# Attention in software-pipelined slots: where one output product stands, which copies go ahead of the exponentials, and filler cut in quarters

## The chip, the cores and the metric

One Trainium2 chip, with one program on all 8 cores, two for each of the four sequences of the batch. Each core has TensorE (PE, with its weight loads shown as PEld), VectorE (DVE), ScalarE (ACT), GpSimd (POOL) and SyncE (SP); each engine works through its own queue in order and waits on semaphores of the others. The metric is the time of one execution on the device in microseconds, that of the slowest core.

## The reference

A transformer layer on `x` of shape (4, 2048, 2048): attention with 16 heads of 128 (causal), then a gated feed-forward with quantized weights, each behind a layer norm and added to its input.

```python
Q = (X @ Wq.T + bq).reshape(B, S, H, d_head) * scale
K = (X @ Wk.T + bk).reshape(B, S, H, d_head) * scale
V = (X @ Wv.T + bv).reshape(B, S, H, d_head)
scores = jnp.einsum('bqhd,bkhd->bhqk', Q, K)
scores = jnp.where(causal[None, None], scores, -jnp.inf)
attn = jax.nn.softmax(scores.astype(jnp.float32), axis=-1).astype(X.dtype)
out = jnp.einsum('bhqk,bkhd->bqhd', attn, V).reshape(B, S, D)
return out @ Wo.T + bo
...
x = x + attention(_layernorm(x))
x = x + ffn(_layernorm(x))      # silu(gate) * up, down; HID = 5632
```

## The kernel before

The two cores of a sequence have different roles. An even core (`ROLES[0]`) computes query tiles 0 to 8 of 128 rows and needs the first 9 key tiles. An odd core (`ROLES[1]`) computes query tiles 9 to 15 (in the code `j` from 0 to 6) and needs all 16 key tiles. Both then run the feed-forward for their own rows.

On a core the program has these stages: layer norm and transposes with the projections of head 0 (to about 129 us on core 7), attention (to 884), output projection and second layer norm (to 946 and a little more), feed-forward. The change is in the attention alone.

Attention runs in slots `k`. A head has `ns` slots: 3 on an even core, with 2, 3 and 4 query tiles (`qt`), and 7 on an odd one, with one query tile each, from the widest (16 key tiles, 2048 columns) to the narrowest (10 key tiles). Slot `k` of an odd core is thus in head `k // 7`; slots 91, 98 and 105 are the first ones of heads 13, 14 and 15. In a slot:

- TensorE: the scores of the slot into PSUM banks 0 to 3 (`pe_s`, L1076, with the mask as one more matmul, L1078), which must wait until the exponentials of the slot before have read these banks. Then the first part of filler, the transposes of the probabilities of the slot before (`pe_tr`, L1093, at most 8 blocks in a part, in bank 4), the second part of filler, the second part of the transposes, and the attention outputs due in this slot (`pe_av`, L1110, bank 5).
- VectorE: the row maxima (`dve_max`, L617), the copy of the first transposes from PSUM (`dve_copy_p`, L645), for each tile the reciprocal and the scaling (`dve_scale`, L626, L629), the copy of the second transposes.
- ScalarE: the exponentials with row sums (`act_exp`, L893), then the copies of the projections which ended in this slot (`act_proj`: K at L880, Q at L883, V at L886), then the copies of attention outputs (`act_av`, L901).

Filler is work that doesn't hang on the softmax: the K and Q projections of the next head, some V projections of later heads (`vshare` says how many in each head: 3 in heads 1 to 4 of an odd core, 4 in the others up to head 12, none in heads 13 and 14), and in the last head the first quarter of the output projection (L1051, 14 heads deep). A projection is 16 matmuls (L1034) into bank 6 or 7 in turn; a new one waits until the one two before it has been copied by ScalarE. It is cut in two units of 8, and `fill_b` spreads the units of a head evenly over its positions, two for each slot. In heads without V the last position is left empty.

`av_slot` says in which slot, counted from the head's first, the output of each group of query tiles (`groups`) is computed. The outputs of an even core's groups are three a head, those of an odd core's two.

A slot's chain is: scores, maximum, exponential, scores of the next slot. A second ring has TensorE only at its side: exponential, reciprocal, scaling, copy of the second transposes, next maximum, next exponential.

Of the kernel before, what the change touches and what calls it, by code (L numbers as in the profile page):

```python
# [29 lines left out]
class Role:  # L30
# [6 lines left out]
    qt: list  # L37
    groups: list
    av_slot: list
    vshare: list  # L40
    fa: list
    hw: int
    dparts: list

    def __post_init__(self):
        self.ns = len(self.qt)
        self.nslot = self.ns * H
        self.kp = self.nt * 128 // self.kw
        self.qp = self.no * 128 // self.qw
        self.own = self.no * 128  # L50
        self.all = self.nt * 128
        self.nb = self.own // self.hw
        self.nq = 2 * self.nb
        self.plain = [[(b, row) for b in range(self.nb) for row in range(2)],
                      [(b, row) for row in (1, 0) for b in range(self.nb)]]
        self.outs = ["P0", "P1"][:2 * (self.nb - 2)] + ["M4", "M3", "M1", "M6", "M7", "M5", "M2"]

        self.tb = [0]
        for k in range(self.nslot):
            self.tb.append(self.tb[-1] + len(self.qt[k % self.ns]))  # L60

        self.pb, self.part_end, self.tile_end, n = [0], {}, {}, 0
        for k in range(self.nslot):
            parts = self.t_parts(k)
            self.pb.append(self.pb[-1] + len(parts))
            for p, part in enumerate(parts):
                for j, _, _, _ in part:
                    n += 1
                    self.tile_end[(k // self.ns, j)] = n
                self.part_end[(k, p)] = n  # L70
        self.ncopy = n

        self.avn = {}
        for k in range(self.nslot + 2):
            for f in self.avs(k):
                self.avn[f] = len(self.avn)

        self.fb = self.fill_b()
        self.pj = {}
        for fs in self.fa:  # L80
            for f in fs:
                self.pj[f] = len(self.pj)
        for k in range(self.nslot + 2):
            for f in self.ends(k, 0) + self.ends(k, 1):
                if f[0] != "o":
                    self.pj[f] = len(self.pj)
        self.npj = len(self.pj)

        self.oseq = [(1, tt, 0) for tt in range(self.no)]
        for tt in range(self.no):  # L90
            self.oseq += [(2, tt, 0), (0, tt, OH)]
        self.oseq += [(3, tt, 0) for tt in range(self.no)]
# [19 lines left out]
            parts.append(part)  # L112
        return parts

    def avs(self, k):

        out = []
        for g, s in enumerate(self.av_slot):
            h, r = divmod(k - s, self.ns)
            if r == 0 and 0 <= h < H:  # L120
                out.append((h, g))
        return out

    def fill_b(self):

        out = [[[], []] for _ in range(self.nslot + 2)]
        vs = [("v", b, i) for b in range(1, 4) for i in range(self.nt)]
        for h in range(H):
            if h < H - 1:
                fs = [("k", h + 1, p) for p in range(self.kp)] + [("q", h + 1, p) for p in range(self.qp)]  # L130
                n = self.vshare[h]
                fs, vs = fs + vs[:n], vs[n:]

                npos = 2 * self.ns if n else 2 * self.ns - 1
            else:
                fs = [("o", 0, tt) for tt in range(self.no)]
                npos = 2 * self.ns + 3
            units = [(f, half) for f in fs for half in range(2)]
            for pos in range(npos):
                k = h * self.ns + pos // 2  # L140
                out[k][pos % 2] += units[pos * len(units) // npos:(pos + 1) * len(units) // npos]
        return out

    def mm_at(self, s, name):

        return (s - 2) * len(self.outs) + self.outs.index(name) + 1

    def ends(self, k, pos):

        return [f for f, half in self.fb[k][pos] if half]  # L150


ROLES = [
    Role(first=0, no=9, nt=9, kw=384, qw=384,
         qt=[[8, 6], [7, 5, 1], [4, 3, 2, 0]], groups=[[6, 7, 8], [3, 4, 5], [0, 1, 2]], av_slot=[3, 4, 4],
         vshare=[2, 2, 2, 2, 1, 3, 2, 2, 2, 3, 2, 2, 2, 0, 0],
         fa=[[], [("v", 0, 0), ("v", 0, 1)], [], [("v", 0, 2)], [("v", 0, 3)], [("v", 0, 4)],
             [("v", 0, 5), ("k", 0, 0)], [("v", 0, 6), ("k", 0, 1)],
             [("v", 0, 7), ("q", 0, 0), ("q", 0, 1), ("k", 0, 2), ("q", 0, 2), ("v", 0, 8)]],
         hw=384, dparts=[0, 8, 18, 31, 44]),  # L160
    Role(first=9, no=7, nt=16, kw=512, qw=448,
         qt=[[6], [5], [4], [3], [2], [1], [0]], groups=[[3, 4, 5, 6], [0, 1, 2]], av_slot=[7, 8],
         vshare=[4, 3, 3, 3, 3, 4, 4, 4, 4, 4, 4, 4, 4, 0, 0],
         fa=[[], [("v", 0, 0), ("v", 0, 1)], [], [("v", 0, 2)], [("v", 0, 3)], [("v", 0, 4)],
# [3 lines left out]
         hw=448, dparts=[0, 12, 22, 33, 44]),  # L168
]


# [40 lines left out]
def build_nc():  # L212
# [22 lines left out]
    with ExitStack() as ctx:  # L235
# [649 lines left out]
            else:  # L885
                a.activation(m.vt[h % 2][:, part * 512:(part + 1) * 512], src, AF.Identity).then_inc(pj_ev, 1)  # L886

        def act_exp(a, r, m, k):
            a.wait_ge(s_mx, r.tb[k + 1])
            c0 = 0  # L890
            for i, j in enumerate(r.qt[k % r.ns]):
                w = r.width(j)
                a.activation(m.pb[k % 2][:, c0:c0 + w], psf[:, c0:c0 + w], AF.Exp,  # L893
                             bias=neg_max(k, i), scale=1.0, accum_out=row_sum(k, i)).then_inc(s_ex, 1)
                c0 += w

        def act_av(a, r, m, h, g):
            a.wait_ge(av_mm, r.avn[(h, g)] + 1)
# [4 lines left out]
        def act_share(a, r, m):  # L903
# [10 lines left out]
                    act_proj(a, r, m, f)  # L914
            a.wait_ge(c_bv, 16)
            for k in range(r.nslot + 2):
                if k < r.nslot:
                    act_exp(a, r, m, k)
                for f in r.ends(k, 0) + r.ends(k, 1):
                    if f[0] != "o":  # L920
                        act_proj(a, r, m, f)
                for h, g in r.avs(k):
                    act_av(a, r, m, h, g)
            a.activation(sm(42), sm(40), AF.Sqrt, bias=sm(40))
            for tt in range(r.no):
# [63 lines left out]
                                     m.pb[i % 2][:, (half * 8 + c) * 128:(half * 8 + c + 1) * 128], IDT.ap())  # L989
                mm.then_inc(ln_tr, 1)  # L990

        def pe_proj_half(t, r, m, f, half):
            kind, h, part = f
            n = r.pj[f]
            if half == 0:
                if n >= 2:
                    t.wait_ge(pj_ev, n - 1)
                if kind == "k":
                    if part == 0:
                        t.wait_ge(wkl, 16 * (h + 1))  # L1000
                    if h == 0:
                        t.wait_ge(ln_ev, 2 * (part + 1) * r.kw // 128)
                elif kind == "q":
                    if part == 0:
                        t.wait_ge(wql, 16 * (h + 1))
                    if h == 0:
                        t.wait_ge(ln_ev, 2 * (r.first + -(-(part + 1) * r.qw // 128)))
                else:
                    if h == 0:
                        t.wait_ge(ln_ev, 2 * (part + 1))  # L1010
            pe_proj_chunks(t, r, m, f, 8 * half, 8 * half + 8)

        def pe_proj_chunks(t, r, m, f, ca, cb):
            kind, h, part = f
# [20 lines left out]
            if cb == NCH:  # L1035
                mm.then_inc(pj_mm, 1)

        def pe_o_part_half(t, r, m, tt, half):
            n = r.npj + tt
            if half == 0:  # L1040
                if tt == 0:
                    t.wait_ge(wol[0], 16)
                    t.wait_ge(av_ev, max(i for (h, _), i in r.avn.items() if h < OH) + 1)

                if tt < 2:
                    t.wait_ge(pj_ev, n - 1)
                else:
                    t.wait_ge(o_ev, tt - 1)
            for c in range(OH // 2 * half, OH // 2 * (half + 1)):
                c0 = c * r.own + tt * 128  # L1050
                mm = t.matmul(bank(6 + n % 2), m.at[:, c0:c0 + 128], m.wo[0][:, c * 512:(c + 1) * 512],  # L1051
                              start=(c == 0), stop=(c == OH - 1))
            if half:
                mm.then_inc(o_mm, 1)

        def pe_fill(t, r, m, units):
            for f, half in units:
                if f[0] == "o":
                    pe_o_part_half(t, r, m, f[2], half)
                else:  # L1060
                    pe_proj_half(t, r, m, f, half)

        def pe_s(t, r, m, k):
            h = k // r.ns
# [183 lines left out]
        def pe_share(t, r, m):  # L1248
# [11 lines left out]
            for i in range(2, r.nt):  # L1260
                pe_transpose_tile(t, m, i)
                for f in r.fa[i]:
                    pe_proj_half(t, r, m, f, 0)
                    pe_proj_half(t, r, m, f, 1)
            t.wait_ge(c_msk, 16)
            t.wait_ge(ln_ev, 2 * r.nt)
            for k in range(r.nslot + 2):
                if k < r.nslot:
                    pe_s(t, r, m, k)
                for part in range(2):  # L1270
                    pe_fill(t, r, m, r.fb[k][part])
                    if 1 <= k <= r.nslot and part < len(r.t_parts(k - 1)):
                        pe_tr(t, r, m, k - 1, part)
                for h, g in r.avs(k):
                    pe_av(t, r, m, h, g)
            t.wait_ge(av_ev, len(r.avn))
            t.wait_ge(s_ex, r.tb[r.nslot])
# [139 lines left out]
```

## Time and profile before

| | us |
|---|---|
| median of 3 runs | 1708.64 |
| lowest of them | 1707.43 |
| the profiled execution | 1709.04 |
| its span on the slowest core, 7 | 1707.5 |
| TensorE busy in it | 1652.4 (97%) |
| VectorE busy | 994.8 (58%) |
| ScalarE busy | 603.6 (35%) |

TensorE carries the time, so what one reads are its idle times and what ended each, by engine and line, and then in which stretch they lie.

### The profile page before, as it was taken

The page shows a single profiled execution, that of the slowest core. Times are in us where ns is not written, and L with a number is a line of the kernel's source. Part 1 is how long each engine was busy: PE and PEld are TensorE (multiplying, and loading weights), DVE is VectorE, ACT ScalarE, POOL GpSimd, SP SyncE. Part 2 cuts the span into 40 slices and gives each one's busy share as a digit, 9 for nine tenths or more (in the row PEclk, how much of TensorE's full clock was granted, in tenths as well). Part 3 has the DMA queues.
Part 4 walks back from the last instruction along what each step waited for, and adds up shares of the span by engine and source line. Part 5 has one row for each costly group of instructions (what it writes and reads, how often), then busy time and mean ns, then how long its engine had stood idle before and what let it go on. Part 6 is the DMA issues. An engine that isn't in the chain of part 4 may idle for free.

```text
span 1707.5 us, 25940 instructions; the slowest of 8 cores (1697.9 to 1707.5 us)
## 1 busy us (share of the span) xinstructions
PE 1652.4 (97%) x9504; PEld 850.3 (50%) x9504; DVE 994.8 (58%) x1391; ACT 603.6 (35%) x702; POOL 112.7 (7%) x165
## 2 busy tenths in 40 slices
PE   2999999999999999999889999999999999999998
PEld 1554555555555555555444545555555554444444
DVE  4745555555555555556745678888888886133211
ACT  1544343443344433334320435555555553000000
POOL 0000000000000000000042000000011000000000
PEclk8999999999999999999999999999999999999999
DMA  9625111031111401041383665555555565997810
GB/s 230 195 63 98 19 20 26 15 73 26 25 26 26 75 13 26 13 74 26 93 209 77 219 107 99 99 99 99 99 99 99 99 99 87 177 194 173 189 51 32
DMA packets 39347, 152.37 MB, mean 89 GB/s; under 512 B 4912, under 2 KB 4912, under 8 KB 33712
## 3 DMA queue, kind: packets, MB, share of 16 engines
q0 software_dynamic: 22608, 103.29, 35.2%
q1 hardware_dynamic: 16608, 47.33, 8.5%
q8 instruction: 83, 1.36, 0.3%
q14 instruction: 48, 0.39, 0.1%
HBM read 239.21 MB, written 14.68 MB: 149 GB/s over the span
## 4 chain that ended last, share of the span: by engine, by line
PE 92%; DVE 3%; issue 2%; DMA 2%; ACT 1%; DVEq 0%; POOL 0%; ACTq 0%; SPq 0%; POOLq 0%
PE PS L1034 30%; PE PS L1201 26%; PE PS L1243 16%; PE PS L1110 5%; PE PS L1134 4%; PE PS L1076 4%; PE PS L1093 4%; DVE SM L617 2%; PE PS L1166 1%; DMA AR<-wvp 1%; PE PS L988 1%; PE PS L1051 1%; ACT AR L893 1%; DMA AR<-x 0%; PE PS L1078 0%
## 5 line engine op out<-in xcount | busy, mean ns | idle before, releaser
L1034 PE MATMUL PS<-AR 128*128 128x512 bf16 (+1 forms) x2560 | 581.0, 377 | 7.4 <-ACT AR L872 7.4
L1201 PE MATMUL PS<-AR 128*128 128x448 bf16 x2352 | 445.2, 352 | 1.5 <-DVE AR L838 1.2
L1034 PEld LDWEIGHTS PS<-AR 128*128 128x128 bf16 x2560 | 242.9, 99 | 257.5 <-issue 16.1
L1201 PEld LDWEIGHTS PS<-AR 128*128 128x128 bf16 x2352 | 230.0, 98 | 216.7 <-issue 2.3
L893 ACT ACTIVATE AR<-PS,SM 128x2048 bf16<-128x2048 f32 (+6 forms) x112 | 184.5, 1648 | 311.1 <-DVE SM L617 311.1
L1243 PE MATMUL PS<-AR 128*128 128x512 bf16 x1232 | 266.1, 379 | 0.0
L617 DVE TENSOR_REDUCE SM<-PS 128x1 f32<-128x2048 f32 (+6 forms) x112 | 211.7, 1890 | 89.6 <-PE PS L1078 85.8
L645 DVE COPY AR<-PS 128x1024 bf16<-128x1024 bf16 x224 | 132.1, 590 | 161.9 <-PE PS L1093 161.4
L1243 PEld LDWEIGHTS PS<-AR 128*128 128x128 bf16 x1232 | 120.5, 98 | 145.3
L943 ACT ACTIVATE AR<-AR,SM 128x2048 bf16<-128x2048 bf16 x82 | 159.2, 1991 | 0.0
L1093 PEld LDWEIGHTS PS<-IDT,AR 128*128 128x128 bf16 x1456 | 99.7, 98 | 58.3 <-issue 11.0
L1093 PE MATMUL PS<-IDT,AR 128*128 128x128 bf16 x1456 | 118.3, 219 | 7.5 <-DVE AR L645 7.5
L948 ACT ACTIVATE AR<-PS 128x448 f32<-128x448 f32 x84 | 45.7, 544 | 213.2 <-PE PS L1201 212.0
L1076 PE MATMUL PS<-AR 128*128 128x512 bf16 (+3 forms) x400 | 97.0, 360 | 7.0 <-ACT AR L893 5.4
L780 DVE TENSOR_TENSOR PS<-PS,AR 128x512 f32<-128x512 f32 x28 | 19.5, 698 | 142.3 <-PE PS L1243 142.3
L1110 PE MATMUL PS<-AR 128*128 128x512 bf16 (+1 forms) x448 | 84.0, 339 | 0.5 <-issue 0.2
L629 DVE TENSOR_SCALAR AR<-AR,SM 128x2048 bf16<-128x2048 bf16 (+6 forms) x112 | 73.2, 653 | 13.1 <-DVE SM L626 1.4
L1134 PE MATMUL PS<-AR 128*128 128x512 bf16 x350 | 76.4, 379 | 1.1 <-ACT AR L901 1.1
L886 ACT ACTIVATE AR<-PS 128x512 bf16<-128x512 f32 x64 | 38.1, 595 | 81.9 <-PE PS L1034 81.9
L1110 PEld LDWEIGHTS PS<-AR 128*128 128x128 bf16 x448 | 42.4, 98 | 37.1 <-issue 0.9
L626 DVE RECIPROCAL SM<-SM 128x1 f32<-128x1 f32 x112 | 18.0, 160 | 72.5 <-ACT AR L893 72.5
L1134 PEld LDWEIGHTS PS<-AR 128*128 128x128 bf16 x350 | 34.0, 98 | 41.4 <-issue 1.3
(70 smaller groups left out, 1090.9 us busy)
## 6 DMA issues: line engine op xcount, KB each, us to landing
AR<-wgp POOLq DMA_DIRECT2D x44, 512.0 KB, 6.6
AR<-wup POOLq DMA_DIRECT2D x44, 512.0 KB, 6.9
AR<-x SPq DMA_DIRECT2D x16, 1024.0 KB, 6.4
AR<-wdp POOLq DMA_DIRECT2D x8, 1408.0 KB, 33.3
AR<-wvp POOLq DMA_DIRECT2D x16, 512.0 KB, 9.4
AR<-wkp POOLq DMA_DIRECT2D x16, 512.0 KB, 5.1
AR<-wqp POOLq DMA_DIRECT2D x16, 512.0 KB, 5.3
AR<-wop POOLq DMA_DIRECT2D x4, 2048.0 KB, 13.8
```

The costliest lines, as they stand in the source:

```text
L617: v.reduce_max(neg_max(k, i), psf[:, c0:c0 + r.width(j)], axis=AX.X, negate=True).then_inc(s_mx, 1)
L629: v.tensor_scalar_mul(p, p, row_rcp(k, i)).then_inc(s_sc, 1)
L645: v.tensor_copy(dst, src).then_inc(p_ev, 1)
L893: a.activation(m.pb[k % 2][:, c0:c0 + w], psf[:, c0:c0 + w], AF.Exp, bias=neg_max(k, i), scale=1.0, accum_out=row_sum(k, i)).then_inc(s_ex, 1)
L943: a.activation(w, w, AF.Identity, bias=sm(41)).then_inc(wr_cv[row], 1)
L1034: mm = t.matmul(out, lhs, rhs, start=(c == 0), stop=(c == NCH - 1))
L1076: t.matmul(psf[:, a0:a1], q, m.kb[h % 2][:, a0 - c0:a1 - c0], start=True, stop=a1 < c1)
L1093: mm = t.transpose(bank16(4)[:, col * 128:(col + 1) * 128], m.pb[k % 2][:, c0 + kt * 128:c0 + (kt + 1) * 128], IDT.ap())
L1110: mm = t.matmul(bank(5)[:, q0:gw], m.vt[h // 4 % 2][:, v0:v0 + 128], m.pt[g][:, kt * gw + q0:(kt + 1) * gw], start=(kt == 0), stop=(kt == ...
L1134: mm = t.matmul(bank(o_bank(n)), m.at[:, c0:c0 + 128], m.wo[dm][:, c * 512:(c + 1) * 512], start=(c == c1), stop=(c == NCH - 1))
L1201: mm = t.matmul(ring(j)[:, 0:r.hw], w[:, c * 128:(c + 1) * 128], h[:, c, :], start=(c == 0), stop=(c == 7))
L1243: mm = t.matmul(ring(j), m.a[k][:, tt * 128:(tt + 1) * 128], m.wd[dm % 2][p][:, (k - k0) * 512:(k - k0 + 1) * 512], start=(k == 0), stop=( ...
```

## The change

Three things. First, each group of attention outputs is now late or not (`av_late`): late ones stay at the end of the slot; the middle group of the even cores (query tiles 3 to 5) comes directly behind the scores, on TensorE and first on ScalarE. Second, ScalarE copies a K, Q or V projection ahead of the slot's exponentials if it ends within the first 8 filler matmuls of the slot (`first_ends`); others which end in the first part are copied behind the first exponential (`between`), which on an odd core, with one exponential in a slot, is where they were. Third, a projection is cut in `cut` pieces: 2 on even cores as before, 4 on odd ones, so that `fill_b` deals in fours (in the output projection of 14 matmuls, in threes and fours).

```diff
-            if r == 0 and 0 <= h < H:
+            if r == 0 and 0 <= h < H and self.av_late[g] == late:
...
-            units = [(f, half) for f in fs for half in range(2)]
+            units = [(f, piece) for f in fs for piece in range(self.cut)]
...
+    def first_ends(self, k):
+        out, n = [], 0
+        for f, piece in self.fb[k][0]:
+            n += NCH // self.cut
+            if piece == self.cut - 1 and n <= 8 and f[0] != "o":
+                out.append(f)
+        return out
...
+         av_late=[True, False, True],
...
+         hw=384, dparts=[0, 8, 18, 31, 44], cut=2),
...
+         av_late=[True, True],
...
+         hw=448, dparts=[0, 12, 22, 33, 44], cut=4),
...
-        def act_exp(a, r, m, k):
+        def act_exp(a, r, m, k, between):
...
+                if i == 0:
+                    for f in between:
+                        act_proj(a, r, m, f)
...
             for k in range(r.nslot + 2):
+                for h, g in r.avs(k, False):
+                    act_av(a, r, m, h, g)
+                early = r.first_ends(k)
+                middle = [f for f in r.ends(k, 0) if f[0] != "o" and f not in early]
+                for f in early:
+                    act_proj(a, r, m, f)
                 if k < r.nslot:
-                    act_exp(a, r, m, k)
-                for f in r.ends(k, 0) + r.ends(k, 1):
-                    if f[0] != "o":
-                        act_proj(a, r, m, f)
-                for h, g in r.avs(k):
+                    act_exp(a, r, m, k, middle)
+                for f in ([] if k < r.nslot else middle) + [f for f in r.ends(k, 1) if f[0] != "o"]:
+                    act_proj(a, r, m, f)
+                for h, g in r.avs(k, True):
                     act_av(a, r, m, h, g)
...
-            pe_proj_chunks(t, r, m, f, 8 * half, 8 * half + 8)
+            pe_proj_chunks(t, r, m, f, NCH * piece // r.cut, NCH * (piece + 1) // r.cut)
...
-            for c in range(OH // 2 * half, OH // 2 * (half + 1)):
+            for c in range(OH * piece // r.cut, OH * (piece + 1) // r.cut):
...
                 if k < r.nslot:
                     pe_s(t, r, m, k)
+                for h, g in r.avs(k, False):
+                    pe_av(t, r, m, h, g)
                 for part in range(2):
                     pe_fill(t, r, m, r.fb[k][part])
                     if 1 <= k <= r.nslot and part < len(r.t_parts(k - 1)):
                         pe_tr(t, r, m, k - 1, part)
-                for h, g in r.avs(k):
+                for h, g in r.avs(k, True):
                     pe_av(t, r, m, h, g)
```

In the changed file the lines of these engines have other numbers: scores L1097 and mask L1099, projections L1055, output projection L1072, transposes L1114, attention outputs L1131; on ScalarE K, Q, V at L893, L896, L899, exponential L906, output copy L917.

TensorE of an odd core in slot 91 (first of head 13), from its scores to its attention output. Before:

```order
L1076 MATMUL PS<-AR 128x512 x4
L1078 MATMUL PS<-MSK,IDT 128x128
L1093 MATMUL PS<-IDT,AR 128x128 x8
L1034 MATMUL PS<-AR 128x512 x8
L1093 MATMUL PS<-IDT,AR 128x128 x2
L1110 MATMUL PS<-AR 128x512 x13
```

and now:

```order
L1097 MATMUL PS<-AR 128x512 x4
L1099 MATMUL PS<-MSK,IDT 128x128
L1055 MATMUL PS<-AR 128x512 x4
L1114 MATMUL PS<-IDT,AR 128x128 x8
L1055 MATMUL PS<-AR 128x512 x8
L1114 MATMUL PS<-IDT,AR 128x128 x2
L1131 MATMUL PS<-AR 128x512 x13
```

Four matmuls of the K projection stand ahead of the first transposes, where none stood; slot 94 has four fewer.

ScalarE of an odd core in slots 95 to 98: exponentials (of 1536, 1408, 1280 and 2048 columns) and the copies of a K and two Q projections. Before:

```order
L893 ACTIVATE AR,SM<-PS,SM 128x1536
L880 ACTIVATE AR<-PS,BKS 128x512
L893 ACTIVATE AR,SM<-PS,SM 128x1408
L883 ACTIVATE AR<-PS,BQS 128x448
L893 ACTIVATE AR,SM<-PS,SM 128x1280
L883 ACTIVATE AR<-PS,BQS 128x448
L893 ACTIVATE AR,SM<-PS,SM 128x2048
```

and now:

```order
L893 ACTIVATE AR<-PS,BKS 128x512
L906 ACTIVATE AR,SM<-PS,SM 128x1536
L896 ACTIVATE AR<-PS,BQS 128x448
L906 ACTIVATE AR,SM<-PS,SM 128x1408
L896 ACTIVATE AR<-PS,BQS 128x448
L906 ACTIVATE AR,SM<-PS,SM 128x1280
L906 ACTIVATE AR,SM<-PS,SM 128x2048
```

Each copy has moved from behind its slot's exponential to ahead of it.

## Rows read from the trace of the kernel before

**Rows 1.** Spans and granted clock of the cores.

```profile
core 3: 1700.8 us, clock 0.997
...
core 6: 1699.3 us, clock 0.998
core 7: 1707.5 us, clock 0.994
```

**Rows 2.** Waits of TensorE on core 7 (total, times, longest).

```profile
PE PS L1093 <- DVE AR L645: 7.5, 7, 1.4
...
PE PS L1076 <- ACT AR L893: 5.4, 6, 2.5
...
PE PS L1076 <- ACT AR L883: 1.3, 2, 0.7
```

**Rows 3.** The same on core 0.

```profile
PE PS L1034 <- ACT AR L880: 15.9, 11, 1.5
PE PS L1110 <- ACT AR L901: 13.2, 16, 0.8
```

**Rows 4.** Busy time by stretches, core 7: stretch, length, PE, PEld, DVE, ACT, POOL, clock, DMA.

```profile
129.00:150.00 21.00, 18.48 (x100) 8.82 (x99) 9.57 (x9) 8.93 (x11) 2.64 (x5) 0.92 0.76 145
150.00:750.00 600.00, 600.00 (x3834) 321.65 (x3833) 336.16 (x442) 238.24 (x324) 18.60 (x34) 1.00 0.18 31
750.00:884.00 134.00, 120.35 (x796) 64.96 (x794) 84.08 (x116) 49.68 (x65) 10.89 (x9) 0.99 0.42 103
```

**Rows 5.** Timeline of core 7, slots 0 and 1: start, length, instruction, idle before.

```profile
130.27 3.62 PE L1034 MATMUL PS<-AR 128*128 128x512 bf16 x16
...
136.41 1.15 PE L1076 MATMUL PS<-AR 128*128 128x512 bf16 x4 [2.52 <-ACT AR L893]
...
137.46 5.11 PE L1034 MATMUL PS<-AR 128*128 128x512 bf16 x16
```

**Rows 6.** Timeline of core 1, slot 1.

```profile
133.99 0.97 PE L1076 MATMUL PS<-AR 128*128 128x512 bf16 x4 [2.52 <-ACT AR L893]
...
134.85 3.62 PE L1034 MATMUL PS<-AR 128*128 128x512 bf16 x16
```

**Rows 7.** Timeline of core 7, end of slot 11.

```profile
208.33 1.54 ACT L893 ACTIVATE AR<-PS,SM 128x1536 bf16<-128x1536 f32 x1 [2.27 <-DVE SM L617]
...
209.68 0.44 PE L1093 MATMUL PS<-IDT,AR 128*128 128x128 bf16 x5
...
210.10 0.75 PE L1076 MATMUL PS<-AR 128*128 128x512 bf16 x3
```

**Rows 8.** Timeline of core 7, slot 98.

```profile
792.82 2.29 DVE L617 TENSOR_REDUCE SM<-PS 128x1 f32<-128x2048 f32 x1 [0.67 <-PE PS L1078]
792.99 1.89 PE L1034 MATMUL PS<-AR 128*128 128x512 bf16 x8
795.02 0.68 DVE L645 COPY AR<-PS 128x1024 bf16<-128x1024 bf16 x1
...
795.85 0.27 PE L1093 MATMUL PS<-IDT,AR 128*128 128x128 bf16 x2 [0.97 <-DVE AR L645]
```

**Rows 9.** Timeline of core 7, slot 97 and the starts behind it.

```profile
787.49 1.68 PE L1034 MATMUL PS<-AR 128*128 128x448 bf16 x8
...
789.54 1.33 ACT L893 ACTIVATE AR<-PS,SM 128x1280 bf16<-128x1280 f32 x1 [2.26 <-DVE SM L617]
...
791.63 1.02 PE L1076 MATMUL PS<-AR 128*128 128x512 bf16 x4 [0.67 <-ACT AR L883]
...
796.27 3.29 PE L1110 MATMUL PS<-AR 128*128 128x512 bf16 x16
```

**Rows 10.** Timeline of core 7, slots 106, 107 and 111.

```profile
842.41 1.86 ACT L893 ACTIVATE AR<-PS,SM 128x1920 bf16<-128x1920 f32 x1 [2.44 <-DVE SM L617]
...
845.59 0.92 PE L1076 MATMUL PS<-AR 128*128 128x512 bf16 x4
...
867.22 2.90 PE L1051 MATMUL PS<-AR 128*128 128x512 bf16 x7
```

More of the change, by code:

```diff
@@ L39 @@
     av_slot: list
+    av_late: list
     vshare: list
@@ L43 @@
     dparts: list
+    cut: int
     def __post_init__(self):
@@ L74, in __post_init__ @@
         for k in range(self.nslot + 2):
-            for f in self.avs(k):
+            for f in self.avs(k, False) + self.avs(k, True):
                 self.avn[f] = len(self.avn)
@@ L113, in t_parts, with avs @@
         return parts
-    def avs(self, k):
+    def avs(self, k, late):
         out = []
@@ L146, in mm_at @@
         return (s - 2) * len(self.outs) + self.outs.index(name) + 1
+    def first_ends(self, k):
[5 more added lines that the diff above has]
+        return out
     def ends(self, k, pos):
-        return [f for f, half in self.fb[k][pos] if half]
+        return [f for f, piece in self.fb[k][pos] if piece == self.cut - 1]
 ROLES = [
@@ L159 @@
              [("v", 0, 7), ("q", 0, 0), ("q", 0, 1), ("k", 0, 2), ("q", 0, 2), ("v", 0, 8)]],
-         hw=384, dparts=[0, 8, 18, 31, 44]),
+         hw=384, dparts=[0, 8, 18, 31, 44], cut=2),
     Role(first=9, no=7, nt=16, kw=512, qw=448,
          qt=[[6], [5], [4], [3], [2], [1], [0]], groups=[[3, 4, 5, 6], [0, 1, 2]], av_slot=[7, 8],
+         av_late=[True, True],
          vshare=[4, 3, 3, 3, 3, 4, 4, 4, 4, 4, 4, 4, 4, 0, 0],
@@ L167 @@
              [("v", 0, 14), ("k", 0, 3), ("q", 0, 1), ("v", 0, 15)]],
-         hw=448, dparts=[0, 12, 22, 33, 44]),
+         hw=448, dparts=[0, 12, 22, 33, 44], cut=4),
 ]
@@ L990, in pe_transpose_tile, with pe_proj_piece @@
                 mm.then_inc(ln_tr, 1)
-        def pe_proj_half(t, r, m, f, half):
+        def pe_proj_piece(t, r, m, f, piece):
             kind, h, part = f
             n = r.pj[f]
-            if half == 0:
+            if piece == 0:
                 if n >= 2:
@@ L1036, in pe_proj_chunks, with pe_o_part_piece @@
                 mm.then_inc(pj_mm, 1)
-        def pe_o_part_half(t, r, m, tt, half):
+        def pe_o_part_piece(t, r, m, tt, piece):
             n = r.npj + tt
-            if half == 0:
+            if piece == 0:
                 if tt == 0:
@@ L1052, in pe_o_part_half @@
                               start=(c == 0), stop=(c == OH - 1))
-            if half:
+            if piece == r.cut - 1:
                 mm.then_inc(o_mm, 1)
         def pe_fill(t, r, m, units):
-            for f, half in units:
+            for f, piece in units:
                 if f[0] == "o":
-                    pe_o_part_half(t, r, m, f[2], half)
+                    pe_o_part_piece(t, r, m, f[2], piece)
                 else:
-                    pe_proj_half(t, r, m, f, half)
+                    pe_proj_piece(t, r, m, f, piece)
         def pe_s(t, r, m, k):
@@ L1262, in pe_share @@
                 for f in r.fa[i]:
-                    pe_proj_half(t, r, m, f, 0)
-                    pe_proj_half(t, r, m, f, 1)
+                    for piece in range(r.cut):
+                        pe_proj_piece(t, r, m, f, piece)
             t.wait_ge(c_msk, 16)
```

## The prediction

> **What bounds the kernel now.** I read the cores first. The time is that of the slowest core, and all four odd cores end behind all four even ones: 1700.8 to 1707.5 us against 1699.3 us at most [rows 1]. So what the change does on the even cores counts only if it makes them some 8 us slower, and what it does on the odd ones counts in full. Core 7 is the slowest; its profiled execution took 1709.04 us, 1.54 us more than its span of 1707.5, and 0.40 us more than the median of 1708.64.
>
> Next the waits of TensorE by what it waited for, on both kinds of core. On core 0 the two large ones are 15.9 us for projection copies of ScalarE (L880, 11 times) and 13.2 us for output copies (L901, 16 times) [rows 3]. Those are what the reordering on even cores addresses, and they lie on cores that are not the last. On core 7 no projection waits for a copy at all: it has 7.5 us of transposes waiting for VectorE's copy L645 (7 times), 5.4 us of scores waiting for the exponential (6 times) and 1.3 us of scores waiting for the copy of Q, L883 (2 times) [rows 2].
>
> Then where these lie. The busy time of TensorE by stretches of core 7 is 18.48 of 21 us from 129 to 150, 600.00 of 600 from 150 to 750, and 120.35 of 134 from 750 to 884 [rows 4]. Twelve and more of the sixteen heads leave no gap. All there is to win is 2.5 us behind the first scores, 13.6 us in the last three heads, and what the half clock costs. The change removes no arithmetic: on an odd core each head has the same number of filler matmuls as before, in the same head. It can gain only where it moves matmuls out of a slot that TensorE fills into one where TensorE waits, within one head.
>
> **The change, term by term (odd cores).** A 512-column matmul costs 0.216 us in a row of its kind: 16 of them take 3.62 us, with a last one of about 0.38 [rows 6].
>
> Slot 0. TensorE does 16 filler matmuls, then waits 2.52 us for the first exponential [rows 5]. With quarters it gets 20: (20 - 16) x 0.216 = 0.87 us of work goes into the wait, and the matmuls are missing later in slots that are full. Gain 0.87; the wait that stays is 1.65 us.
>
> Heads 1 to 4 have nine projections each. Slot 11 (and its like in the next three heads) has only 16 matmuls of 448 columns: its last transposes start at 209.68 and are through at about 209.96 (five of 0.055), the exponential ends at 209.87, and the next scores start at 210.10 [rows 7], so 0.14 us are lost. After, the leanest slot has 20 matmuls. Gain 4 x 0.14 = 0.56.
>
> Slots 91, 98 and 105, the first of the last three heads. The first filler position is empty, so after 8 transposes and 8 matmuls TensorE waits 0.97 us for the copy L645, which comes behind a row maximum of 2.29 us on VectorE [rows 8]. With quarters, 4 matmuls go ahead of the first transposes (3 in slot 105). TensorE then arrives 0.87 us later at the same wait, for VectorE's two steps are where they were: the maximum starts at 792.82, the copy ends at 795.70, the transposes start at 795.85 in either case. The wait is filled, not shortened. It would pay if the four matmuls came from a full slot; they come from slots 94 and 101. There the period is set by a ring through ScalarE and VectorE (exponential, reciprocal, scaling, copy L645, next maximum, next exponential), as the missing slack shows: around slots 94 to 97 every score waits for an exponential or a copy. Gain nothing there. The second transposes may run on into the attention output without a fresh start, which cost 0.31 us (two transposes at 795.85 are through at 795.96, the output starts at 796.27 [rows 8, 9]). I take half of it, 0.15 for each of three heads: 0.45 (between 0 and 0.93).
>
> The copy ahead of the exponential. Where a projection ends within the first 8 filler matmuls, ScalarE now copies it before it exponentiates. In slot 97, the matmuls start at 787.49 and end at 789.17; a copy of 0.62 us would then end near 789.87, and the exponential, which began at 789.54, would begin near 789.80: 0.25 late. By the same sum slots 95 and 96 lose about 0.16 and 0.07. Against these 0.48 us stands that the next head's scores no longer wait for that copy: they started at 791.63, 0.76 us behind the exponential's end (789.54 + 1.33), and elsewhere they start 0.23 behind one [rows 7, 9]; that gives back 0.53. Net zero (0.05 for each of two heads). What is late next is the same exponential.
>
> In heads 0 to 12 the odd cores get 26 such copies with 8 matmuls ahead of them. Each may push the exponential by 0.25 us or less. They are priced at nothing because the leanest slot after has 20 matmuls, 4 x 0.19 to 0.22 = 0.8 us more than the slot of rows 7 in which TensorE was only 0.14 us short. If that cover were gone they would cost 26 x 0.25 = 6.5 us.
>
> The last head fills with the first output projection, 14 matmuls a tile, now in parts of 3 or 4. By slots 105 to 111 the filler was 7, 14, 7, 14, 14, 7, 14 and becomes 10, 11, 10, 14, 11, 10, 14, and 35 left behind the last scores become 32 (21 and 18 behind slot 111 itself). Slot 106 is full: its exponential ends at 844.27 and the next scores start only at 845.59 [rows 10]. Three matmuls fewer: gain 0.65 (0.23 behind the exponential would allow 844.5). Slots 107 and 110 take three more each into waits, slot 109 gives three from the ring, and the tail has three fewer: gain 0.65 there, if TensorE and not the last scaling sets it. Between 0 and 0.65.
>
> Sum on an odd core: 0.87 + 0.56 + 0.45 + 0.65 + 0.65 = 3.2 us.
>
> **The clock.** Behind the 2.52 us wait the 16 filler matmuls took 5.11 us on core 7, at half the clock (1.2 GHz; the mean granted in the stretch is 0.92 [rows 4]), and 3.62 us on core 1 after the same wait [rows 5, 6]: 1.49 us, on three of the four odd cores. A second drop, on core 7 alone, came after the last scores, where 7 matmuls took 2.90 us [rows 10] for 1.67 at the full clock; with the transposes behind it, about 1.7 us. Both follow waits which the change makes shorter. Whether they go can't be read; I take half of the first, 0.75 us.
>
> The Trainium skill, "TensorE: Matmul & The Clock Gate", section "What's actually happening", says that the gate samples activity on a time base of its own, so that one kernel meets different numbers of slow matmuls from run to run. Core 1 against core 7 agrees.
>
> Forecast: 1709.04 - 3.2 - 0.75 = 1705.1 for an execution like the profiled one, and 1704.7 from the median of 1708.64.
>
> **The even cores.** Attention output of the middle group moves from the end of the slot to directly behind the scores, and the short K copy ahead of the exponentials. If both waits of rows 3 go, the even cores end up to 15.9 + 13.2 = 29 us earlier, near 1670. Behind the output, ScalarE has its copy first in the slot, ahead of exponentials that have to wait for the maxima anyway. The metric doesn't see any of it.
>
> **The rivals.** (a) Both drops of the clock go with the waits: 3.2 + 1.49 + 1.7 = 6.4 us, 1702.2. For it: waits of 1.0 us between them (rows 8) left no drop. Against: 1.65 us of the first wait stay. (b) The ring takes everything back: VectorE and ScalarE set the last three heads and a drop of the clock moves in somewhere: 1708.6. For it: most of the 13.6 us of waits from 750 on [rows 4] are in the ring. Against: term one lies outside it. (c) Slower: the 26 copies ahead of the exponentials. Place: slots of heads 0 to 12. Price 6.5 us, so 1708.6 - 3.2 + 6.5 = 1711.9. It decides as soon as TensorE's work in a slot exceeds maximum plus copy plus exponential by less than 0.25 us; by rows 7 there are about 0.7. (d) Splitting the filler finer makes TensorE hop between banks more often (936 rows in its order for 908), each hop a moment of idleness, and the clock falls in heads where it never did: one drop of 1.49 us in each of 16 heads, 24 us, 1729. Against: 600 us with four and more hops a slot and a clock of 1.00 [rows 4].
> The Trainium skill, same page, section "A second HAM failure mode: psum-queue depth-cycling", describes such a kernel, whose cycling through PSUM banks made the clock swing. The rows of this case don't show it.
> (e) The change does what it says, but for the wrong cores: that is inside (b), the odd part being worth nothing.
>
> **Chances.** Forecast (1703 to 1707) 0.52; (a) or somewhat more (1699.5 to 1703) 0.20; (b) (1707 to 1709.5) 0.18; (c) 0.06; (d) 0.01; something larger than I see, to either side, 0.03. The range 1699.5 to 1709.5 takes in the first three and the bounds of the terms (0.87, the first alone, to 3.7, with the whole of the third, and 0 to 3.2 of the clock beside them). A measurement of this kernel tells about 2%, 34 us, from no change; no case but the last reaches that: faster 0.01, same 0.97, slower 0.02.
>
> **What would show it.** In the changed profile, on an odd core: the wait behind the first scores 1.6 to 1.7 us instead of 2.52; 100% busy from 150 to 750 still; the waits for L645 smaller in sum than 7.5 us but the first slots of heads 13 and 14 no shorter; no wait of scores for the copy of Q; TensorE's 512-column run after the first wait at either 3.6 or 5.1 us. On an even core: both waits of rows 3 nearly gone and a span near 1670. The prediction is wrong if the gap from 150 to 750 opens (c, d), if the last three heads get shorter by more than 2 us (then the ring did not hold), or if an even core is the slowest.

## The result, and the profile after

Executions in which one die ran at a lower clock are left out of all times and ratios here and below, which puts the median of the kernel before at 1708.50 us instead of 1708.64. The changed kernel takes 1702.32 us (median of 7 runs, 1701.42 to 1703.81); the ratio is 0.9965, 95% interval 0.9954 to 0.9977. That is 6.2 us less by the medians, well below 2% but clear of zero. The forecast was 1704.7, the range 1699.5 to 1709.5.

The spans of the changed kernel's cores, to be set beside [rows 1]:

```profile
core 0: 1666.5 us, clock 0.999
core 1: 1696.6 us, clock 1.000
...
core 3: 1702.2 us, clock 0.996
core 4: 1668.4 us, clock 0.997
core 5: 1701.2 us, clock 0.999
core 6: 1666.2 us, clock 0.996
core 7: 1698.4 us, clock 0.999
```

The even cores are 30 to 33 us faster and end 28 us ahead of any odd one, so nothing of that is in the time. Their two great waits [rows 3] are all but gone. Waits of TensorE on core 0:

```profile
PE PS L1131 <- ACT AR L917: 0.8, 1, 0.8
PE PS L1055 <- ACT AR L893: 0.6, 1, 0.6
```

Core 3 is now the slowest, where core 7 was. No core is bound to be last: in the seven executions of the changed kernel it was core 1, 3 or 5. In the profiles the first score starts anywhere between 124 and 130 us, on core 3 at 130.15; what spreads these starts was not varied. To compare kernels without that, I take the odd cores from the start of their first score matmul to the start of TensorE's last matmul in the program (called "first score to end" below), and cut that at the starts of the slots' scores. For the profiled executions, in us:

| core 3, from first score | before | changed |
|---|---|---|
| head 0 | 47.88 | 45.33 |
| heads 1 to 4 | 183.06 | 182.15 |
| heads 5 to 12 | 391.93 | 391.93 |
| head 13 | 39.42 | 39.48 |
| head 14 | 39.61 | 39.39 |
| head 15 and tail, to the output projection | 50.93 | 50.20 |
| all the rest | 819.01 | 818.91 |
| sum | 1571.8 | 1567.4 |

All four odd cores of the changed kernel agree within 0.05 us. Those of the kernel before don't: 1570.0 (core 1), 1571.8, 1571.9 and 1573.4 us (core 7). They differ by steps of about 1.7 us, one for each drop of the clock: core 1 has none, cores 3 and 5 one, core 7 two. So 2.6 us (1570.0 - 1567.4) come from the work's order, and the rest from the clock.

The start of attention on core 3 of the changed kernel, timeline:

```profile
137.21 0.97 PE L1097 MATMUL PS<-AR 128*128 128x512 bf16 x4 [1.66 <-ACT AR L906]
...
138.07 2.75 PE L1055 MATMUL PS<-AR 128*128 128x512 bf16 x12
```

The wait is 1.66 us for the 2.52 of [rows 5], and behind it 12 matmuls take 2.75 us, full clock. The busy time of the stretches, against [rows 4]:

```profile
129.00:150.00 21.00, 19.34 (x112) 9.53 (x110) 10.95 (x12) 9.60 (x12) 2.64 (x5) 1.00 0.81 149
150.00:745.00 595.00, 595.00 (x3809) 319.43 (x3808) 335.16 (x438) 236.93 (x319) 18.74 (x34) 1.00 0.18 31
745.00:884.00 139.00, 126.90 (x837) 67.35 (x835) 86.65 (x121) 53.05 (x68) 16.16 (x12) 1.00 0.45 107
```

The granted clock is 1.00 in the first stretch (it was 0.92), TensorE is still busy throughout from 150 us, and 12.1 us of idleness remain at the end. What waits there has changed places, as [rows 2] against these of core 3 show:

```profile
PE PS L1097 <- ACT AR L906: 7.2, 11, 1.7
PE PS L1114 <- DVE AR L658: 4.5, 7, 1.0
```

Transposes wait 3.0 us less for VectorE's copy; scores wait 1.8 us more for exponentials, in 11 places for 6, though the first of these waits is 0.86 shorter. No score waits for the copy of Q.

### The profile page after: what moved, and what is told of

Its sections match the earlier page's. It is cut to its first block, busy times and chain, and to the rows that moved or that the text cites. A ratio compares the mean times of both kernels' runs of the same rounds, so it can differ in the third digit from the quotient of the medians.

```text
span 1702.2 us, 25940 instructions; the slowest of 8 cores (1666.2 to 1702.2 us)
## 1 busy us (share of the span) xinstructions
PE 1648.7 (97%) x9504; PEld 848.6 (50%) x9504; DVE 996.7 (59%) x1391; ACT 605.4 (36%) x702; POOL 112.9 (7%) x165
## 4 chain that ended last, share of the span: by engine, by line
PE 93%; DVE 2%; ACT 2%; DMA 2%; issue 1%; POOL 0%; DVEq 0%; ACTq 0%; SPq 0%; POOLq 0%
PE PS L1055 31%; PE PS L1222 26%; PE PS L1264 16%; PE PS L1131 5%; PE PS L1097 5%; PE PS L1155 4%; PE PS L1114 4%; PE PS L1187 1%; ACT AR L906 1%; DMA AR<-wvp 1%; DVE SM L630 1%; PE PS L1009 1%; DMA AR<-x 0%; PE PS L1099 0%; PE PS L1072 0%
## 5 line engine op out<-in xcount | busy, mean ns | idle before, releaser
L1055 PE MATMUL PS<-AR 128*128 128x512 bf16 (+1 forms) x2560 | 579.7, 376 | 7.6 <-ACT AR L885 7.6
L1055 PEld LDWEIGHTS PS<-AR 128*128 128x128 bf16 x2560 | 242.3, 98 | 255.9 <-issue 13.9
L1222 PEld LDWEIGHTS PS<-AR 128*128 128x128 bf16 x2352 | 230.0, 98 | 216.7 <-issue 2.3
L906 ACT ACTIVATE AR<-PS,SM 128x2048 bf16<-128x2048 f32 (+6 forms) x112 | 184.3, 1646 | 175.5 <-DVE SM L630 175.5
L1264 PEld LDWEIGHTS PS<-AR 128*128 128x128 bf16 x1232 | 120.6, 98 | 145.3
L1114 PEld LDWEIGHTS PS<-IDT,AR 128*128 128x128 bf16 x1456 | 99.1, 98 | 57.5 <-issue 11.1
L1114 PE MATMUL PS<-IDT,AR 128*128 128x128 bf16 x1456 | 117.8, 219 | 4.9 <-DVE AR L658 4.5
L1097 PE MATMUL PS<-AR 128*128 128x512 bf16 (+3 forms) x400 | 96.9, 360 | 7.4 <-ACT AR L906 7.2
L899 ACT ACTIVATE AR<-PS 128x512 bf16<-128x512 f32 x64 | 38.2, 597 | 130.2 <-PE PS L1055 130.2
L1131 PE MATMUL PS<-AR 128*128 128x512 bf16 (+1 forms) x448 | 84.0, 339 | 0.3
L893 ACT ACTIVATE AR<-PS,BKS 128x512 bf16<-128x512 f32 x64 | 43.7, 684 | 62.6 <-PE PS L1055 62.6
L1131 PEld LDWEIGHTS PS<-AR 128*128 128x128 bf16 x448 | 42.4, 98 | 36.9 <-issue 0.7
```

The source lines that it names most:

```text
L1055: mm = t.matmul(out, lhs, rhs, start=(c == 0), stop=(c == NCH - 1))
L1097: t.matmul(psf[:, a0:a1], q, m.kb[h % 2][:, a0 - c0:a1 - c0], start=True, stop=a1 < c1)
L1114: mm = t.transpose(bank16(4)[:, col * 128:(col + 1) * 128], m.pb[k % 2][:, c0 + kt * 128:c0 + (kt + 1) * 128], IDT.ap())
L1131: mm = t.matmul(bank(5)[:, q0:gw], m.vt[h // 4 % 2][:, v0:v0 + 128], m.pt[g][:, kt * gw + q0:(kt + 1) * gw], start=(kt == 0), stop=(kt == ...
L1222: mm = t.matmul(ring(j)[:, 0:r.hw], w[:, c * 128:(c + 1) * 128], h[:, c, :], start=(c == 0), stop=(c == 7))
L1264: mm = t.matmul(ring(j), m.a[k][:, tt * 128:(tt + 1) * 128], m.wd[dm % 2][p][:, (k - k0) * 512:(k - k0 + 1) * 512], start=(k == 0), stop=( ...
```

## Experiments

All ran on eight cores with the kernel before beside them (median 1708.12 us beside the first four, 1708.09 beside the others). The diffs are against the changed kernel. "First score to end" is of the odd cores in the profiled execution.

**The even cores' part alone.** On odd cores pieces of 8 and no early copy:

```diff
-            if piece == self.cut - 1 and n <= 8 and f[0] != "o":
+            if not self.first and piece == self.cut - 1 and n <= 8 and f[0] != "o":
-         hw=448, dparts=[0, 12, 22, 33, 44], cut=4),
+         hw=448, dparts=[0, 12, 22, 33, 44], cut=2),
```

> Only the even cores' part of the change: middle output behind the scores, early and between copies on even cores; on odd cores the engines' order is that of the kernel before (pieces of 8, no early copies). Theory: the even cores end near 1667 us as in the changed kernel and the time stays at that of before, 1708 to 1709 us, since an odd core is last. From first score to end an odd core takes 1570.0 us, as core 1 before, plus 1.7 for each drop of the clock. Rival, that even cores slow the odd ones through shared memory or power: the odd cores' 1570.0 gets shorter by some of the 2.6 us that the whole change gave, or the drop of the clock behind the first scores is gone with the 2.52 us wait still there.

Ratio 0.9997 (0.9987 to 1.0007), median 1707.35 us. Core 3 ends at 1706.2 us and core 0 at 1668.3. The even part is worth nothing to the time. The odd cores' stretches are those of the kernel before to 0.03 us where no drop of the clock falls, but this time all four have both drops, so 1573.4 to 1573.5 us each. The place behind the first scores on core 3:

```profile
135.15 1.59 PE L1097 MATMUL PS<-AR 128*128 128x512 bf16 x4 [2.52 <-ACT AR L906]
...
136.65 4.67 PE L1055 MATMUL PS<-AR 128*128 128x512 bf16 x16
```

and the one behind the last scores:

```profile
864.34 0.38 PE L1114 MATMUL PS<-IDT,AR 128*128 128x128 bf16 x4 [1.35 <-DVE AR L658]
...
866.07 3.19 PE L1072 MATMUL PS<-AR 128*128 128x512 bf16 x7
```

16 matmuls in 4.67 us instead of 3.62, 7 in 3.19 instead of 1.67. The second drop is thus not a peculiarity of core 7: the same odd program has it on one core in one execution and on four in another.

**Quarters without early copies on the odd cores.** Even cores as changed:

```diff
-            if piece == self.cut - 1 and n <= 8 and f[0] != "o":
+            if not self.first and piece == self.cut - 1 and n <= 8 and f[0] != "o":
```

> The changed kernel without early copies on the odd cores: quarters there, each projection copied behind the exponential; even cores as changed. Theory (ring of ScalarE and VectorE; the early copies neither help nor hurt in sum): from first score to end 1567.4 us on an odd core, within 0.3, no drop of the clock behind the first scores; slots 95 and 96 shorter by 0.16 and 0.08 us, and slot 98's scores late behind the copy of Q again; time 1702 to 1703. Rival: the quarters need the early copies, because a projection then starts while the one two before it is uncopied: waits of the projections for ScalarE's copies appear between 150 and 745 us and the 1567.4 grows by over 1 us.

Ratio 0.9981 (0.9971 to 0.9990); first score to end 1570.3 us on three cores and 1570.0 on the fourth, without a drop. The rival was right, though slots 95 and 96 did get shorter as the theory had it (4.88 and 4.54 us). Head 0 takes 45.63 us (changed: 45.33) and heads 5 to 12 394.34 (391.93): 0.30 us in each of nine heads. Slot 37 of core 3 shows it:

```profile
374.81 2.75 PE L1055 MATMUL PS<-AR 128*128 128x512 bf16 x12
377.20 1.75 ACT L906 ACTIVATE AR<-PS,SM 128x1792 bf16<-128x1792 f32 x1 [2.36 <-DVE SM L630]
...
377.85 2.95 PE L1055 MATMUL PS<-AR 128*128 128x512 bf16 x12
...
378.94 0.68 ACT L893 ACTIVATE AR<-PS,BKS 128x512 bf16<-128x512 f32 x1
```

and the same slot of the changed kernel:

```profile
376.10 2.75 PE L1055 MATMUL PS<-AR 128*128 128x512 bf16 x12
...
377.22 0.69 ACT L893 ACTIVATE AR<-PS,BKS 128x512 bf16<-128x512 f32 x1 [1.09 <-PE PS L1055]
378.49 1.75 ACT L906 ACTIVATE AR<-PS,SM 128x1792 bf16<-128x1792 f32 x1 [0.58 <-DVE SM L630]
...
379.13 2.65 PE L1055 MATMUL PS<-AR 128*128 128x512 bf16 x12
```

The third K projection ends after four matmuls of the slot, the fourth takes the next 8 and, behind the transposes, 8 more; then the first Q projection wants the third's bank. If that is copied behind the exponential, the copy ends at 379.62 us, where the projection was due at 379.58 (377.85 + 8 x 0.216); with the signal it starts 0.30 us late, and the second run of 12 takes 2.95 us instead of 2.65. With pieces of 8 the first Q projection began only in slot 38. The early copy comes 3.0 us sooner in the slot (1.12 us behind the start of the first 12 matmuls instead of 4.13) and costs nothing here, since ScalarE then waits 0.58 us for the maximum anyway.

This run also shows the clock's share by itself. Its odd cores take as long as core 1 before (1570.3 against 1570.0 us), so the order earns nothing, but no core drops its clock, and the median is 1704.49 us, 3.6 us below the kernel before (by the interval of the ratio, 1.7 to 5.0). The early copies then bring the other 2.9 us (1570.3 - 1567.4).

**Early copies without quarters on the odd cores.**

```diff
-         hw=448, dparts=[0, 12, 22, 33, 44], cut=4),
+         hw=448, dparts=[0, 12, 22, 33, 44], cut=2),
```

> The changed kernel with pieces of 8 on the odd cores, so only the early copies are new there (now in every slot of heads 13 and 14 where a K or Q ends in the first 8 matmuls). Theory: heads 0 to 12 as in the kernel before (the 0.86 and 0.90 us are not gained), in heads 13 and 14 the early copies push the exponentials by 0.1 to 0.25 us in each of slots 93 to 97 and give 0.5 back before slot 98: 0 to 0.7 us longer a head than the 39.4 and 39.6 of before. First score to end 1570 to 1571.5 us without drops of the clock, 1709 us in time. The first wait is 2.52 us and three or four odd cores have the drop behind it. Rival (the early copies are what gains in the last heads): heads 13 and 14 shorter than before.

Ratio 1.0013 (0.9985 to 1.0042), no difference; one execution of 1731.03 us widens the interval, and the median is 1707.55 us. Head 0 gains nothing (46.19 us where the clock held, as on core 1 before), heads 1 to 4 are 0.71 longer (183.77), which the theory did not have: slot 9 and its like, where a K is copied ahead of the exponential, take 5.37 us instead of 5.19. Heads 13 and 14 are 0.24 and 0.23 longer (39.66, 39.84), as expected. Three of four cores have the first drop of the clock, one the second. So of the odd part's gain in order neither half brings it alone: the quarters need the copies, and the copies have a use only with the quarters.

**12 filler matmuls in slot 0 instead of 20.**

```diff
+            at = [pos * len(units) // npos for pos in range(npos + 1)]
+            if self.first and h == 0:
+                at = [0, 3] + [3 + i * (len(units) - 3) // 12 for i in range(13)]
...
-                out[k][pos % 2] += units[pos * len(units) // npos:(pos + 1) * len(units) // npos]
+                out[k][pos % 2] += units[at[pos]:at[pos + 1]]
```

> The changed kernel with 12 filler matmuls in slot 0 of the odd cores instead of 20, the rest spread over the other slots of head 0. Theory (filler is shifted into a wait at 0.216 us a matmul, and the drop of the clock follows the length of the wait): the wait of the second scores is 1.65 + 8 x 0.216 = 3.4 us, head 0 is 1.7 us longer at full clock, and the drop comes on every odd core and adds 1.7 more: 3.4 us in sum, 1705.7 us. Rival (whether the clock drops does not hang on this wait): 1.7 us more and no drop, 1704.0; second rival (the lean slot changes nothing, the work is elsewhere): 1702.3.

Head 0 takes 48.74 us, 3.41 more than in the changed kernel, as forecast (1.73 for eight matmuls, 1.68 for the drop); median 1705.27 us, ratio 0.9986 (0.9977 to 0.9996), first score to end 1570.8 to 1571.0 us. All four odd cores drop their clock. Core 3:

```profile
133.79 1.43 PE L1100 MATMUL PS<-AR 128*128 128x512 bf16 x4 [3.38 <-ACT AR L909]
...
135.12 3.97 PE L1058 MATMUL PS<-AR 128*128 128x512 bf16 x12
```

**28 filler matmuls in slot 0.** The same edit with 7 in place of 3.

> The changed kernel with 28 filler matmuls in slot 0 of the odd cores instead of 20, the rest spread over the other slots of head 0. Theory (0.216 us a matmul moved into the wait until it is full): the 1.65 us wait of the second scores takes 8 x 0.216 = 1.73, so it is gone; head 0 goes from 45.33 to 43.6 us, no drop of the clock, first score to end 1565.7 us, time 1700.6. Rival (head 0 then misses filler later, a slot with 16 to 18 matmuls meets the ring or a copy): a new wait in slots 2 to 6 takes back 0.3 us or more.

Head 0 takes 43.60 us on all four cores; first score to end 1565.75 to 1565.87. Ratio 0.9961 (0.9944 to 0.9978), on three executions of 1698.5 to 1702.1 us. No wait is left before the second scores, and no new one in head 0:

```profile
129.72 3.83 PE L1058 MATMUL PS<-AR 128*128 128x512 bf16 x17
...
133.48 0.97 PE L1100 MATMUL PS<-AR 128*128 128x512 bf16 x4
```

Waits of 3.38, 2.52, 1.66 and 0 us before the second scores go with a drop of the clock on 4 of 4, on 10 of 12 (kernel before, even part alone, early copies alone), on 0 of 16 (changed kernel, quarters alone, last heads by hand, early copies at 4 only) and on 0 of 8 odd cores profiled (this run and both layouts), four cores from each execution.

**The last three heads by hand.** The changed kernel with these units in each position of heads 13 and 14, and of head 15:

```diff
+            if self.first and h >= 13:
+                n = [1, 2, 1, 1, 2, 2, 2, 2, 2, 3, 2, 2, 2] if h < 15 else [1, 2, 1, 2, 2, 2, 2, 2, 2, 2, 2, 2, 2, 2, 1, 1, 0]
+                at = [sum(n[:i]) for i in range(npos + 1)]
```

> The changed kernel with the filler of the odd cores' last three heads laid by hand: in heads 13 and 14 the second slot, which is full because of the attention output, has 8 matmuls instead of 16, and the fourth and fifth have 16 and 20 instead of 12 and 16; in head 15 slots 107 to 110 have 14 each and the last slot none instead of 7. Theory (only the full slots count, the others are bound by the ring, which has room for these): the second slots shorter by 1.1 us, from 7.0 to the ring's 5.9, slots 94 and 95 unchanged, so heads 13 and 14 at 38.4 us each and head 15 with its tail 0.5 to 1.2 us shorter: first score to end 1564.3 to 1565.0, time 1699.5. Rival (the ring's slots have no room, their idle times are its own start-up waits): slots 94 and 95 grow by the 0.87 us they get and nothing is gained.

Half right. Slot 92 goes from 7.00 to 6.27 us, not 5.9; slot 94 stays at 5.22; slot 95 grows from 5.04 to 5.53, as four more matmuls (0.86 us) were more than the 0.38 us of idle time that it had. Slot 101, the like of 94 in head 14, goes back from 5.22 to 5.50. Head 13 gains 0.40 us (39.08), head 14 0.03 (39.36), head 15 with its tail 1.74 (48.46), more than the 0.5 to 1.2 expected. First score to end 1565.2 us, ratio 0.9954 (0.9939 to 0.9968). What holds slot 92 at 6.27 is VectorE, by a path I had left out:

```profile
755.57 2.16 DVE L634 TENSOR_REDUCE SM<-PS 128x1 f32<-128x1920 f32 x1 [1.87 <-PE PS L1103]
...
757.65 0.68 DVE L662 COPY AR<-PS 128x1024 bf16<-128x1024 bf16 x1
...
758.48 0.61 PE L1118 MATMUL PS<-IDT,AR 128*128 128x128 bf16 x8 [0.83 <-DVE AR L662]
```

The second transposes of a slot can't start until the copy behind the row maximum has freed bank 4, 3.0 us behind the scores' end (755.25 + 0.22 to 758.48), and the attention output (1.95 us) comes behind them. Slot 106 of the changed kernel stands at the same 6.27 us.

**Both layouts.** The edits of the last two runs together.

> The changed kernel with both layouts of filler (28 matmuls in slot 0, the last three heads by hand). Theory: the two lie in different heads and add up: first score to end 1562.6 to 1563.3 us on an odd core, time 1697.5 to 1698.5, 10 us below the kernel before. Rival: a drop of the clock comes back somewhere, plus 1.7.

1698.43 us median, ratio 0.9944 (0.9931 to 0.9957), the fastest version here: 9.7 us below the kernel before, some 3.6 below the changed one by the ratios. First score to end 1563.5 us on all four odd cores, head 0 43.60, head 15 48.46: the two add up to 0.1 us, at a value just above the forecast (1562.6 to 1563.3), by what the layout of the last heads missed. No clock drop. Its slowest core:

```profile
core 6: 1663.8 us, clock 0.999
core 7: 1697.1 us, clock 1.000
```

**Early copies only where a projection ends within 4 matmuls.**

```diff
-            if piece == self.cut - 1 and n <= 8 and f[0] != "o":
+            if piece == self.cut - 1 and n <= (4 if self.first else 8) and f[0] != "o":
```

> The changed kernel with the early copy on odd cores only where a projection ends within the first 4 filler matmuls, not 8. Theory (the 0.30 us waits of the first Q projection that the run without early copies showed in nine heads come from K projections ending after 4 matmuls; the copies at 8 only push exponentials): heads 0 to 12 as in the changed kernel (45.33, 182.15, 391.93), slots 95 and 96 back at 4.88 and 4.54, the copy of Q late again before slot 98: heads 13 and 14 within 0.2 us of the changed kernel, first score to end 1567.2 to 1567.5. Rival (the copies at 8 matter too, since a V projection is waited for as well): heads 1 to 12 longer by 0.3 us each where one is left out.

As the theory had it: 45.33, 182.15 and 391.93 us in heads 0 to 12, heads 13 and 14 39.41 and 39.31 (changed: 39.48 and 39.39), first score to end 1567.3; ratio 0.9963 (0.9950 to 0.9976). Slots 95 and 96 are back at 4.88 and 4.54 us. So the 0.30 us in nine heads are kept by the copy of the K that ends after 4 matmuls, and the copies at 8 earn nothing. What one at 8 does to slot 95 of the changed kernel:

```profile
775.93 1.75 DVE L630 TENSOR_REDUCE SM<-PS 128x1 f32<-128x1536 f32 x1
...
777.35 0.69 ACT L893 ACTIVATE AR<-PS,BKS 128x512 bf16<-128x512 f32 x1 [2.83 <-PE PS L1055]
...
777.94 1.53 ACT L906 ACTIVATE AR<-PS,SM 128x1536 bf16<-128x1536 f32 x1
```

and without it:

```profile
772.17 1.75 DVE L630 TENSOR_REDUCE SM<-PS 128x1 f32<-128x1536 f32 x1
...
774.01 1.54 ACT L906 ACTIVATE AR<-PS,SM 128x1536 bf16<-128x1536 f32 x1 [3.25 <-DVE SM L630]
```

The exponential starts 2.01 us behind the start of the maximum with the copy ahead of it, and 1.84 without: 0.17 us late.

## Why the prediction was right, and where it was not

The main step held: only the odd cores count, their heads 5 to 12 have nothing to give, and the even part, which took some 30 us off its own cores, moved the time by nothing (the run of it alone, 0.9997). The direction and the size within a few microseconds follow from that. The terms, against core 1, whose clock never fell in the kernel before:

| term | forecast | measured |
|---|---|---|
| slot 0, four matmuls into the wait | 0.87 | 0.86 |
| heads 1 to 4 | 0.56 | 0.90 |
| first slots of heads 13 and 14, and the copies there | 0.30 | 0.15 |
| head 15 and tail | 1.45 | 0.72 |
| sum of the order | 3.2 | 2.6 |
| clock | 0.75 | 3.4 at most |

Slot 0 was right to 0.01 us, and runs with 12 and 28 matmuls there confirm the price at both sides. Heads 1 to 4 lost 0.22 us each before, not 0.14. The 0.14 of slot 11 were read rightly (4.60 to 5.32 us, so 0.72 more for four more matmuls that cost 0.86); the other 0.08 lay in slot 9 and its like (5.19 to 5.97), which the prediction did not look at.

The wait in slots 91 and 98 was indeed filled, not shortened, and the fresh start that might go behind it gave 0.15 us in slot 91 (7.84 to 7.69) but 0.02 in slot 98. Why is open: slot 91 takes 7.84 or 7.85 us with the quarters alone and with early copies at 4 only. The early copies cost slots 95 and 96 0.16 and 0.08 us, as worked out, and their return was less than forecast: slots 97 and 104 got 0.02 and 0.17 us shorter, not 0.28 (0.53 less 0.25). Slot 101, where I expected nothing, gained 0.28 (5.50 to 5.22). In head 15 slot 106 gained 0.30 instead of 0.65: it was taken for a full slot down to what the exponential allows, but there, as in slot 92 above, the second transposes wait for VectorE's copy, which stops it at 6.27 us. The tail gained 0.34 instead of 0.65, as its transposes now wait for the copy behind the last scaling: on core 3 the copy ends at 868.66 us and they start at 868.81, where TensorE was ready at 868.50 (four matmuls of 0.216 from 867.64).

The step that failed in size is the clock. The forecast took half of one drop, 0.75 us; rival (a), both drops gone, is what happened, and the time lies in its band (1699.5 to 1703, chance 0.20), not in that of the forecast (1703 to 1707, 0.52). On core 7, which set the time, first score to end went from 1573.4 to 1567.4: 6.0 us, 2.6 by order and 3.4 by two drops of 1.7. That the 1702.2 of rival (a) comes within 0.1 us is in part luck: its order was 0.6 too high, and its first drop, priced at 1.49 by the 16 matmuls alone, cost 1.69 (head 0 in 47.88 us against 46.19 on core 1). The reason for it was sound (both drops follow waits that the change shortens), but no row of the kernel before gave the odds. I gave even ones for the first drop where 1.66 us are left of a 2.52 us wait, and none in 16 core profiles with 1.66 us had it. And the second drop, seen on one core of four, got no term; the even part alone had it on four of four.

The same 2.52 us wait was followed by a drop on 10 of 12 core profiles of the kernel before and its like, and the drop began between 0.20 and 1.24 us behind the start of the second scores. The Trainium skill, "TensorE: Matmul & The Clock Gate", section "What's actually happening", says that the point at which the clock changes varies from run to run. These profiles agree.

One term is missing from the prediction altogether. It counted and priced the 26 early copies of heads 0 to 12 that have 8 matmuls ahead of them, at nothing, and that held: the run with early copies at 4 only leaves them out and takes the same time in these heads. But 13 more copies have 4 matmuls ahead, and nine of them, of a K in heads 0 and 5 to 12, keep the quarters from losing 0.30 us each, 2.7 us, by which the order's whole gain of 2.6 would have been gone (1570.3 against 1570.0 us with the quarters alone). I had looked for what the copies delay and not for what the quarters make wait. That the order still came out at 2.6 is thus owed to a part of the change that the forecast did not see.

Rival (b) fell with the terms above, though its ring is real: 12.1 of the 13.6 us of waits at the end remain. Rival (c) fell for heads 0 to 12: with pieces of 4 ScalarE's exponential has room there; with pieces of 8 they cost 0.71 us in heads 1 to 4 (early copies alone). Rival (d) fell with the clock at 1.00 from 150 to 745 us. What decides the second drop is open: it came in 6 of 12 core profiles with pieces of 8 and in none of 28 with quarters, and the quarters cut a wait of 1.35 us there (0.71 on core 3 of the changed kernel), but nothing in that stretch was varied alone.

## What to carry to other kernels

Where an engine is full in most slots and waits in a few, the gain of any reordering is what it moves out of a full slot into a waiting one; work moved between two waiting slots is worth little or nothing, however much shorter a wait reads (slot 94 gave up four matmuls and kept its 5.22 us). Cutting filler finer can make a producer start nearer behind the one whose buffer it reuses, so look whether the release of that buffer must come earlier too (here in nine heads, 0.30 us each). And with several roles in one program, first ask which role ends last.

## What the hardware showed that was not expected

A drop of TensorE's clock to 1.2 GHz is a price on a wait, and not a small one: 1.7 us behind a wait of 2.52 us. In profiles of the odd cores it came on 4 of 4 with a wait of 3.38 us, 10 of 12 with 2.52, 0 of 16 with 1.66, so that on a core that had it, removing 0.86 us of a wait gave 2.55 (head 0, 47.88 to 45.33 us). The wait was varied only through the filler ahead of it, so its length and the work before it changed together, and which of the two decides is not shown. The second drop came behind waits of 1.35 and 0.63 us with others shortly before them, on 6 of 12, while a single wait of 1.66 us brought none on 16: the longest single wait doesn't tell all.
